# Third LayerNorm by halves of the tokens: first half beside the second half's attention, second half from on-chip tiles

## The edit

ln3 is done in two halves of 1024 tokens. The statistics of the first half are formed during the second half's steps dc 0 to 7 (two reloaded tiles a step); its mean, variance, range and scale are at dc 8 to 10; at dc 10 to 15 its tiles are loaded again, scaled, rounded and stored as fp16 in a new DRAM tensor `qd`, which is loaded straight into the first half's block tiles during the Wo products. The second half's output tiles stay in SBUF (`late`) and are also stored; each is squared and added to the statistics directly behind its residual add. After the last product come the totals, the range, the differences of the first half's blocks (`first_blocks`), and scaling, rounding and blocks of the second half. The barrier and the reload of ln3 are gone; gu2's first products wait block by block. To make room, `blk` becomes `blk0` and `blk1`, ln1 forms its blocks by token half (14 operations on 512 elements for 7 on 1024), and PE sums in fp32 what DVE has added up over the channels, in place of 128 bf16 matmuls with ones.

```diff
+        def third_step(h, dc):
+            if h != 1:
+                return range(0), range(0)
+            start = {10: 0, 11: 2, 12: 5, 13: 8, 14: 11, 15: 14, 16: 16}
+            return (range(2 * dc, 2 * dc + 2) if dc < 8 else range(0),
+                    range(start[dc], start[dc + 1]) if dc >= 10 else range(0))
...
 # PE, gate/up product
+                        if not first and j == 0:
+                            e.wait_ge(S["dve"], at("dve", "ln3", "blk", i, p))
...
 # PE, behind attention()
-            barrier(e, "tensor", "wo")
-            e.wait_ge(S["pool"], at("pool", "ones", "ln3"))
-            ln("ln3", True)
+            e.wait_ge(S["dve"], at("dve", "ln3", "stat", 1, NG - 1))
+            third_total(1, "sum")
+            third_total(1, "ssq")
+            third_flips(1)
+            third_spread(1)
+            e.wait_ge(S["ph_ld"], at("ph_ld", 0))
             phi_columns("ln3")
...
 # DVE
+            def third_stat(h, g):
...
+                    for dst, op in ((SUM3[h], ALU.add), (MAX3[h], ALU.max), (MIN3[h], ALU.min)):
+                        e.tensor_tensor(out=dst, in0=dst, in1=x, op=op).then_inc(
+                            S["dve"], tick("dve", "ln3", "acc", h))
+                e.wait_ge(S["act"], at("act", "ln3", "sq", h, g))
...
+                    e.tensor_tensor(out=SSQ3[h], in0=SSQ3[h], in1=SQ3[h], op=ALU.add).then_inc(
+                        S["dve"], tick("dve", "ln3", "stat", h, g))
+            def first_quant(t):
+                k = 16 + t
+                e.wait_ge(S[f"x3_ld{k % 3}"], at(f"x3_ld{k % 3}", k))
+                scaled(0, X3(k), t)
...
+                rounded(QOUT(t), X3(k), "q0", t)
+            def second_blocks(i):
...
+                for g in (i, i + 8):
+                    scaled(1, X2(g), g)
+                own()
+                rounded(BLK(i, B11, 1), X2(i)[:, 0:512], "b11", i)
+                rounded(BLK(i, T1, 1), X2(i)[:, 512:1024], "b12", i)
+                rounded(blk1[:, i * 3584 + 512:i * 3584 + 1536], X2(i + 8), "b2", i)
+                sums_of_blocks(i, 1)     # four differences of 128x512 fp16
...
 # DVE, in the second half's steps, behind scan_step(h, dc)
+                        sums, quants = third_step(h, dc)
+                        for g in sums:
+                            third_stat(0, g)
+                        if (h, dc) == (1, 8):
+                            third_mean(0)
+                            third_var(0)
+                        if (h, dc) == (1, 9):
+                            third_range(0)
+                        if (h, dc) == (1, 10):
+                            third_scale(0)
+                        for t in quants:
+                            first_quant(t)
...
 # DVE, in the Wo products
+                        if h == 1:
+                            third_stat(1, hc)
...
 # DVE, behind attention()
-            barrier(e, "vector", "wo")
-            ln("ln3", True)
-            quantise("ln3")
-            phi_ready("ln3")
+            third_mean(1)
+            third_var(1)
+            for i in range(3):
+                first_blocks(i)
+            third_range(1)
+            for i in range(3, 6):
+                first_blocks(i)
+            third_scale(1)
+            e.wait_ge(S["ph_ld"], at("ph_ld", 0))
+            tick("dve", "ln3", "phi", n=0)
+            for i in range(8):
+                second_blocks(i)
+                if i in (1, 2):
+                    first_blocks(i + 5)
             gu("gu2", False)
...
 # ACT, behind the conversion that follows product n
+                        for g in third_step(h, i - 1)[0] if i > 0 else ():
+                            third_square(0, g)      # waits for DVE's stat of tile g - 1
...
 # SP
             def gu2(st):
                 def row_a(j):
                     if j < 2:
-                        e.wait_ge(S["dve"], at("dve", "ln3", "blk", 7))
+                        e.wait_ge(S["pe"], at("pe", "att", "mm", 127, 1))
```

More of the change, by code:

```diff
@@ L33 @@
         + [f"zt_ld{i}" for i in range(5)] + [f"re_ld{i}" for i in range(4)]
-        + [f"x2_st{i}" for i in range(4)])
+        + [f"x2_st{i}" for i in range(4)] + [f"x3_ld{i}" for i in range(3)]
+        + [f"qd_st{i}" for i in range(4)] + [f"pb_ld{i}" for i in range(8)] + ["ph_st", "ph_ld"])
 class Count:
@@ L316, in program @@
                         "raw_ld0", "raw_ld1", "raw_ld2", "aw_ld0", "aw_ld1", "xt_ld0", "xt_ld1", "xt_ld2",
-                        "xq_ld0", "xq_ld1", "xq_ld2"]
+                        "xq_ld0", "xq_ld1", "xq_ld2", "x3_ld0", "x3_ld1", "x3_ld2", "ph_ld"]
+               + [f"pb_ld{i}" for i in range(8)]
                + [f"{s}{i}" for s in ("row_ld", "xh_ld", "re_ld") for i in range(4)]
@@ L325, in program @@
                + [f"slot_st{i}" for i in range(8)] + [f"row_st{i}" for i in range(4)],
-               "gpsimd": ["pool"]}
+               "gpsimd": ["pool", "ph_st"] + [f"qd_st{i}" for i in range(4)]}
         def barrier(e, eng, stage):
@@ L507, in re_load, with x3_load @@
                         S[f"re_ld{hc % 4}"], tick(f"re_ld{hc % 4}", h, hc, n=16))
+                def x3_load(k):
+                    g = k if k < 16 else QTILE(k - 16)
+                    if k == 0:
+                        e.wait_ge(S["dve"], at("dve", "att", "mix", 1, 2, NG - 1, 1))
+                        for hc in (12, 13, 14, 15):
+                            e.wait_ge(S[f"x2_st{hc % 4}"], at(f"x2_st{hc % 4}", 0, hc))
+                    elif k >= 19:
+                        e.wait_ge(S["dve"], at("dve", "ln3", "q0", k - 19))
+                    elif k >= 3:
+                        e.wait_ge(S["act"], at("act", "ln3", "sq", 0, k - 3))
+                        e.wait_ge(S["dve"], at("dve", "ln3", "stat", 0, k - 3))
+                    e.dma_start(out=X3(k), in_=x2d[g][:, 0:1024]).then_inc(
+                        S[f"x3_ld{k % 3}"], tick(f"x3_ld{k % 3}", k, n=16))
@@ new lines, in block_load @@
+                def block_load(i):
+                    if i == 0:
+                        for kind in range(2):
+                            e.wait_ge(S["pe"], at("pe", "att", "mm", NUMBER[1, "vk"[kind], NG - 1], 1))
+                        for t in range(12, 16):
+                            e.wait_ge(S[f"qd_st{t % 4}"], at(f"qd_st{t % 4}", t))
+                    if i == 6:
+                        for t in range(2):
+                            e.wait_ge(S["pe"], at("pe", "ln3", "total", 1, "ssq", t))
+                    e.dma_start(out=blk0[:, i * 3584:i * 3584 + 3072].rearrange("p (a s) -> p a s", a=2)[:, :, 0:512],
+                                in_=qd[i].rearrange("p (a s) -> p a s", a=2)).then_inc(
+                        S[f"pb_ld{i}"], tick(f"pb_ld{i}", i, 0, n=16))
+                    e.dma_start(out=blk0[:, i * 3584 + 512:i * 3584 + 1536], in_=qd[i + 8]).then_inc(
+                        S[f"pb_ld{i}"], tick(f"pb_ld{i}", i, n=16))
@@ L517, in attention @@
                             xt_load(16 + g)
+                    if h == 1 and 5 <= m < 51 and m % 3 == 2:
+                        for part, first in zip(third_step(1, m // 3 - 1), (0, 16)):
+                            for k in part:
+                                x3_load(first + k)
+                    if h == 1 and 55 <= m < 61:
+                        block_load(m - 55)
                     if h == 0 and m in (50, 51):
@@ L717, in half_stat, with third_total, third_flips, third_spread @@
                              stop=True).then_inc(S["pe"], tick("pe", "att", "stat", h, which, t))
+            def third_total(h, which):
+                src = {"sum": SUM3, "ssq": SSQ3}[which][h]
+                for t in range(2):
+                    e.matmul(out=pb[FIN_BANK[h, which] + t][:], lhsT=onesf[:], rhs=src[:, PIECE(t)], start=True,
+                             stop=True).then_inc(S["pe"], tick("pe", "ln3", "total", h, which, t))
+            def third_flips(h):
+                e.wait_ge(S["dve"], at("dve", "ln3", "amx", h))
+                e.wait_ge(S["dve"], at("dve", "ln3", "var", h, 1))
+                for i in range(8):
+                    m = e.transpose(out=pb[FIN_BANK[h, "flip"] + i // 4][:, (i % 4) * 128:(i % 4 + 1) * 128],
+                                    in_=MAX3[h][:, i * 128:(i + 1) * 128], identity=eyef[:])
+                    if i % 4 == 3:
+                        m.then_inc(S["pe"], tick("pe", "ln3", "flip", h, i // 4))
+            def third_spread(h):
+                for t in range(2):
+                    e.wait_ge(S["dve"], at("dve", "ln3", "diag", h, t))
+                    e.matmul(out=pb[FIN_BANK[h, "spread"] + t][:], lhsT=onesf[:], rhs=DIAG3[h][:, PIECE(t)],
+                             start=True, stop=True).then_inc(S["pe"], tick("pe", "ln3", "spread", h, t))
             def attention():
-                def product(n, bank, src, ready):
+                def product(n, bank, src, ready, between=None):
                     for t in range(2):
```

(98 more changed lines are left out.)

154 lines of the change are left out of this document (131 added, 23 removed).

## The computation

```python
x = x + 0.5 * ffn(layernorm(x), w_gate_up, w_down)
x = x + attn(layernorm(x), time_decay, time_first, time_mix_*, Wk, Wv, Wr, Wo)
x = x + 0.5 * ffn(layernorm(x), w_gate_up, w_down)

def ffn(x, w_gate_up, w_down):             # w_gate_up 16384x2048, w_down 2048x8192
    h = bitlinear(x, w_gate_up)            # activations rounded to 127/max|x| of their token,
    a, b = split(h, 2)                     # weights rounded to -1, 0, 1 by 0.5 * mean|w|
    return bitlinear(silu(a) * b, w_down)

def attn(x, ...):                          # shifted = x one token earlier
    k = (x * mk + shifted * (1 - mk)) @ Wk.T        # v and r alike; r through a sigmoid
    num, den = decaying sums over the tokens of exp(k) * v and exp(k)
    return (r * num / den) @ Wo.T
```

## Where the time went without the edit

| what | value |
|---|---|
| three timed runs | 6847.9, 6869.48, 7133.73 us (median 6869.48) |
| profiled execution: own time / span | 6849.37 us / 6847.8 us |
| spans of the 8 cores | 6795.4 to 6847.8 us |
| PE / DVE / ACT / POOL busy share | 85% / 66% / 37% / 6% |
| PE busy in tenths, slices 21 to 30 of 40 (171.2 us each) | 9 8 9 9 3 2 9 9 9 9 |
| DVE busy in tenths, same slices | 8 5 5 3 6 8 5 5 5 5 |
| PE clock in tenths, same slices | 9 9 9 9 6 5 9 9 9 9 |

### Its profile

The page is one execution under the profiler, slowest core; times in us unless marked ns, Lnnn a source line. Parts: engine busy times, 40 slices in busy tenths (PEclk is TensorE's granted clock), DMA queues, the critical chain, the costliest instruction groups (busy, mean ns, idle before and its releaser), DMA issues.

```text
span 6847.8 us, 85966 instructions; the slowest of 8 cores (6795.4 to 6847.8 us)
## 1 busy us (share of the span) xinstructions
PE 5814.3 (85%) x26057; PEld 2578.6 (38%) x26057; DVE 4552.2 (66%) x5790; ACT 2499.6 (37%) x3160; POOL 379.5 (6%) x262
## 2 busy tenths in 40 slices
PE   2129999888888889996988993299999999998899
PEld 0014444333333333442433441144444444444344
DVE  3747778888888777658775536855555555587733
ACT  5666665555554000107655642033333333300000
POOL 0000002333333000000000000000000000000000
PEclk6569999999999999997999996599999999999999
DMA  9988886877787769553686462022222222286934
GB/s 322 333 307 291 294 301 205 234 228 233 229 234 218 229 184 260 176 173 131 212 272 194 153 227 104 22 87 88 88 87 87 89 87 87 93 249 179 259 105 133
DMA packets 446291, 1280.90 MB, mean 187 GB/s; under 512 B 41024, under 2 KB 131472, under 8 KB 376208
## 3 DMA queue, kind: packets, MB, share of 16 engines
q1 hardware_dynamic: 239152, 865.34, 39.3%
q10 hardware_dynamic: 206688, 410.06, 19.7%
HBM read 983.74 MB, written 291.50 MB: 186 GB/s over the span
## 4 chain that ended last, share of the span: by engine, by line
PE 56%; DMA 18%; DVE 16%; issue 6%; ACT 3%; ACTq 1%; DVEq 0%; SPq 0%
PE pb L598 32%; PE pb L671 13%; PE pb L725 10%; DMA adn<-wst 5%; DMA wraw<-wgu 4%; DMA gst<-g1d 3%; DVE gst L1123 2%; DVE u L1011 1%; DVE ta L957 1%; ACT wraw L1802 1%; DMA x1d<-otmp 1%; DMA xs<-x_cT 1%; DVE gmax L995 1%; DVE u L1002 1%; DVE sx L1033 1%
## 5 line engine op out<-in xcount | busy, mean ns | idle before, releaser
L598 PE MATMUL pb<-blk,sx 128*128 128x512 f16 x6144 | 1405.7, 381 | 83.9 <-DVE u L1002 44.5
L671 PE MATMUL pb<-qb,aring 128*128 128x512 f16 x6144 | 1356.4, 384 | 91.9 <-DVE qb L1144 35.3
L598 PE MATMUL pb<-blk,tb 128*128 128x512 f16 x4096 | 932.3, 381 | 57.3 <-ACT u L1543 57.0
L598 PE MATMUL pb<-blk,ta 128*128 128x512 f16 x4096 | 930.4, 380 | 2.0 <-DVE cols L934 0.8
L671 PEld LDWEIGHTS pb<-qb,aring 128*128 128x128 fp8e4 x6144 | 604.9, 99 | 843.5 <-issue 138.8
L598 PEld LDWEIGHTS pb<-blk,sx 128*128 128x128 f16 x6144 | 598.4, 98 | 832.3 <-issue 130.8
L598 PEld LDWEIGHTS pb<-blk,tb 128*128 128x128 f16 x4096 | 399.6, 98 | 557.5 <-issue 86.8
L598 PEld LDWEIGHTS pb<-blk,ta 128*128 128x128 f16 x4096 | 399.1, 98 | 496.2 <-issue 24.6
L995 DVE TENSOR_TENSOR gmax<-pb,gmax 128x512 f32<-128x512 f32 x512 | 354.3, 692 | 324.4 <-ACT pb L1500 286.1
L1531 ACT ACTIVATE c<-pb 128x512 f32<-128x512 f32 x256 | 150.0, 594 | 851.7 <-PE pb L598 843.2
L1123 DVE TENSOR_TENSOR gst<-gst,q2t 128x512 f32<-128x512 f32 x512 | 351.0, 686 | 68.5 <-DMA gst<-g1d 67.5
(11 more groups left out here) (202 smaller groups left out, 6553.7 us busy)
## 6 DMA issues: line engine op xcount, KB each, us to landing
raw<-wgu SPq DMA_DIRECT2D x128, 1024.0 KB, 8.8
raw<-wdn SPq DMA_DIRECT2D x128, 1024.0 KB, 6.7
gst<-g1d SPq DMA_DIRECT2D x512, 256.0 KB, 5.1
aring<-adn SPq DMA_DIRECT2D x224, 512.0 KB, 5.1
wraw<-wgu ACTq DMA_DIRECT2D x64, 1024.0 KB, 10.5
wraw<-wgu SPq DMA_DIRECT2D x64, 1024.0 KB, 10.5
g1d<-c ACTq DMA_DIRECT2D x256, 256.0 KB, 4.2
g1d<-u ACTq DMA_DIRECT2D x256, 256.0 KB, 2.4
```

Of the source, the lines that this page charges most:

```text
L598: m = e.matmul(out=pb[bank + p][:], lhsT=w[:, i * 128:(i + 1) * 128], rhs=BLK(i, b, p), start=start and i == 0, stop=stop and i == 7, skip ...
L671: m = e.matmul(out=pb[c][:], lhsT=ARING(n)[:, k * 128:(k + 1) * 128], rhs=QB(p, role, k), start=(k == 0), stop=(k == 31))
```

## A guess before measuring

The prediction took TensorE to set the pace in the attention's second half, and VectorE's ln3 work behind the last Wo product to be wholly on the path. 6850 - 187 + 15 = 6678 us, with scatter 6685, range 6650 to 6740.

## Timing with the edit

The edit saved 2.3% of the run time.

The changed kernel is faster: 0.9767 of the time before, with a 95% interval of 0.974 to 0.9794. Two of its six timed runs, 6702.69 and 6707.0 us, are set against the three shortest before, 6847.9, 6857.78 and 6869.48 us; the plain medians of six, 6991.52 us and 6953.75 us before, are not used for the ratio, because in the other four runs of the changed kernel the cores of one die had a lower granted clock. The profiled execution took 6707.0 us with a span of 6705.0 us; its cores lie at 6674.5 to 6705.0 us.

The account below looks back on a forecast made before the run.

Parts of the forecast that it names:

- 187 us saved: Between the last Wo product and gu2: the stretch falls from 290 to 103 us, so 187 us are saved.
- 290 us before and 103 us after: Behind the last Wo product: ln3 alone for 290 us before; about 106 us less 3 us of early first products after.
- 8.1 were forecast: Behind Wo, each of eight second_blocks: four fp32 operations at 1.225 us, rounding, four fp16 differences; near 8.1 us, together 65 us.
- The way to the scale: Behind Wo: last tile's statistics, totals, variance, range and scale, with six first_blocks between them, about 38 us.
- The loss 15 us: Time given back in the attention's second half by VectorE's added work: 15 us, within 5 to 45.
- the 2.4 us a step: Second half's steps: VectorE idles 2.4 us a step for ScalarE's reciprocal, shrinking when VectorE runs late; 21 to 22 us a step.
- The Wo part: Second half's Wo products: adds and statistics make 6.3 us, beside 6.9 us for each product.
- The feared way to no gain: Second half: ScalarE's squares wait for statistics, delay exponentials; added 128 and 78 us unhidden, about 6870 us; within 2% 0.20.
- 7 us for scatter: Whole kernel: some scatter upward lifts the sum from 6678 to 6685 us.

## Afterwards

### Why the time fell

**The main cause.** Before the change TensorE had no full work between the last Wo product of the attention and the second feed-forward: 311.4 us at the median of the cores, most of it VectorE's statistics and quantisation of 2048 tokens. In the changed kernel this stretch is 125.9 us, 185.5 less. With only the first half's work put back behind the Wo products it was 271.7 us; with only the second half's statistics put back it was 189.0 us. So 146 us are the first half's work, which found VectorE idle beside the attention's products. Against the 185.5 us stand 14 us given back in the second half's steps and 12 in the Wo products: 160 us, of some 6860. The profiled executions differ by 143 us; the other stages scatter by 11 to 16 us each.

The other 40 us can be told only in part. The second half's statistics are worth 63 us by their own run. The trace of the kernel before shows a second gain that no run tested. Behind the barrier VectorE stood still for 46 us in two waits, and for 46 to 50 us on every core. Core 5, first VectorE, then ScalarE's queue and ScalarE:

```profile
4113.70 1.23 DVE L818 CAST xb<-xs 128x2048 bf16<-128x2048 f32 x1 [10.58 <-DMA xs<-x2d]
4150.61 1.23 DVE L818 CAST xb<-xs 128x2048 bf16<-128x2048 f32 x1 [35.69 <-PE pb L561]
...
4107.74 38.75 ACTq L1786 DMA_DIRECT2D xs<-x2d  x8
4146.59 1.91 ACT L1437 ACTIVATE xsq<-xs 128x2048 bf16<-128x2048 f32 x1 [62.72 <-DMA xs<-x2d]
```

10.6 us are the barrier and the first tile's transfer. The 35.7 us have another source: in the program ScalarE issues its eight reloads, each but the first two behind the landing of an earlier one, before it squares the first tile, and VectorE's second tile waits for TensorE's sum of that square. In the changed kernel neither wait is left. On the other side the new statistics are dearer for VectorE: 88 us for 2048 tokens before (its cast to bf16, maximum and minimum of 16 tiles), about 73 us for each 1024 tokens now, since it adds up sum and squares itself. With the small operations now done once for each half, these terms come near the 40 us; the balance was not tested term by term.

**"187 us saved": right in the difference, wrong in both of its terms.** The forecast had 290 us before and 103 us after, where 311.4 and 125.9 us were measured: 21 and 23 us short, and that the two errors cancel is luck. For before, the forecast ended at 4405 us, and the last block was done only at 4409.5; behind it came in line the scaling of the row factors, their turning into columns on TensorE (7 us) and the first products on `ta`. Core 2 of the kernel before, TensorE:

```profile
4411.06 6.95 PE L591 MATMUL pb<-onesf_s,phi 1*128 1x1 f32 x32 [137.23 <-DVE phi L939]
4417.94 7.60 PE L598 MATMUL pb<-blk,ta 128*128 128x512 f16 x24
4425.38 5.34 PE L598 MATMUL pb<-blk,sx 128*128 128x512 f16 x24
```

After, it priced each operation nearly right but put them edge to edge. The trace of the changed kernel, core 1, one pair of tiles in the stretch behind Wo (start, us):

```profile
4233.28 1.36 DVE L1570 TENSOR_SCALAR blk<-late 128x512 f16<-128x512 f32 x3
4234.75 0.42 DVE L1587 TENSOR_TENSOR blk<-blk 128x512 f16<-128x512 f16 x1
...
4236.87 1.23 DVE L1563 TENSOR_TENSOR late<-late,sc 128x1024 f32<-128x1024 f32 x1
4238.20 1.23 DVE L1566 TENSOR_TENSOR late<-late,sc 128x1024 f32<-128x1024 f32 x1
4239.53 1.23 DVE L1563 TENSOR_TENSOR late<-late,sc 128x1024 f32<-128x1024 f32 x1
4240.86 1.23 DVE L1566 TENSOR_TENSOR late<-late,sc 128x1024 f32<-128x1024 f32 x1
4242.19 1.36 DVE L1570 TENSOR_SCALAR blk<-late 128x512 f16<-128x512 f32 x3
```

Each operation waits for the one before and starts 0.10 us behind its end; from one pair's rounding to the next pair's is 8.9 us, where 8.1 were forecast, and eight of them make 6 us. The way to the scale was put at 38 us, with the statistics of the last tile, and took 47, from 4141.3 to 4188.0 us: for the first 12 of these VectorE is still at the statistics of the last two tiles. That the pairs' operations are on the path was tested: without the subtraction of the mean, 16 operations less, the stretch was 20.2 us shorter. The Trainium skill, page "VectorE: DVE Perf Modes", section on the TRN2 errata, gives an fp32 two-tensor add as (N + 151) / 0.96 ns, an estimate of 1224 ns for N = 1024; the 1225 ns of the traces agree.

**"The loss 15 us", all of it in the attention's steps and nothing in the Wo products: this is the step that failed.** 26 us were given back, 14 in the steps and 12 in the Wo products.

The steps' part was sized well: 333.7 to 347.5 us. VectorE was full there to the brim, as forecast. A whole step, core 5 of the changed kernel (length, then busy time of TensorE, its weight loads, VectorE, ScalarE and GpSimd, clock, DMA share, GB/s):

```profile
3838.00:3859.00 21.00, 20.60 (x97) 9.18 (x95) 20.10 (x20) 13.96 (x14) 0.00 (x0) 1.00 0.48 170
```

VectorE is busy for 20.1 us in 21; yet of this step's three products TensorE starts one late, by 0.40 us, where VectorE's first product with v (L1448) has not yet freed the bank:

```profile
3841.66 7.07 PE L826 MATMUL pb<-xv,wb 128*128 128x512 bf16 x32 [0.40 <-DVE sc L1448]
```

The forecast named as slack the 2.4 us a step in which VectorE waits for ScalarE's reciprocal. That was a part of it. VectorE's idle time ahead of its two groups that wait for ScalarE, core 5, before (3659 to 3992 us) and after (3672 to 4019 us):

```profile
L1349 DVE TENSOR_TENSOR sc<-sc,ek 128x1024 f32<-128x1024 f32 x15 | 18.4, 1226 | 47.1 <-ACT ek L1749 47.1
L1322 DVE COPY sc<-cols 128x1 f32<-128x1 f32 x16 | 2.5, 154 | 103.7 <-ACT ek L1736 103.7
```

```profile
L1469 DVE TENSOR_TENSOR sc<-sc,ek 128x1024 f32<-128x1024 f32 x15 | 18.4, 1226 | 11.9 <-ACT ek L2065 10.7
L1442 DVE COPY sc<-cols 128x1 f32<-128x1 f32 x16 | 2.4, 148 | 20.8 <-ACT ek L2052 20.8
```

The wait for the reciprocal fell from 47.1 to 10.7 us. The larger wait, for the exponentials at the start of a step, fell from 103.7 to 20.8 us. The two falls, 119 us, are nearly all of the 124 us of added work. Only in the last steps, with three tiles to round in each, is a product 1.3 us late. About half of the 14 us, 6.6 us on core 5, are TensorE's waits for VectorE; some 6 us more are the fp32 totals, transposes and spread of the first half's statistics, which now stand between TensorE's own products (3 x 1.72 and 0.87 us, start to start); the last 1 to 2 us stay open. That VectorE had no room left was tested: one more operation for 15 of the tiles made the steps 19 us longer.

The Wo part was forecast as nothing, since VectorE's adds and statistics, 6.3 us, fit into a product's 6.9 us. They do fit; it was the weights that came late, a resource that the forecast never looked at. The thirteen loads of Wo weights (`wst`) of core 5, size and median time to landing, before (3992 to 4102 us) and after (4019 to 4138 us):

```profile
wst<-wo SPq DMA_DIRECT2D x13, 1024.0 KB, 10.2
```

```profile
wst<-wo SPq DMA_DIRECT2D x13, 1024.0 KB, 11.7
...
blk<-qd SPq DMA_DIRECT2D x12, 256.0 KB, 14.8
```

For the eight loads from 4055 us on, while the first half's rounded tiles (`blk<-qd`) come in, the median is 14.2 us; from 4028 us on before it was 10.3. With the rounded tiles' loads behind the last product it was 10.9 to 12.1 us on four cores in the same part of Wo. The program has two buffers for `wst`, and a load waits until ScalarE has converted the tile two before it (1.91 us). So a weight comes at best every (landing + 1.91) / 2 us, an estimate of 6.1 us at 10.3, of 8.1 us at 14.2 and of 6.4 to 7.0 us at 10.9 to 12.1; a product takes 6.9 us. Measured, the conversions of core 5 are 6.1 us apart before (4034.98 to 4077.99 us) and 8.6 us after (4063.48 to 4114.97 us). It also explains why without the rounded tiles' loads some cores are free of the loss and some are not. TensorE waits for the converted weights (`wb`), and ScalarE for their transfer. Core 5 of the changed kernel:

```profile
4097.55 1.91 ACT L2021 ACTIVATE wb<-wst 128x2048 bf16<-128x2048 f32 x1 [6.62 <-DMA wst<-wo]
...
4099.71 7.07 PE L826 MATMUL pb<-rq,wb 128*128 128x512 bf16 x32 [2.41 <-ACT wb L2021]
...
4062.00:4100.00 38.00, 33.87 (x157) 15.06 (x156) 26.72 (x27) 13.88 (x10) 0.00 (x0) 1.00 1.01 318
```

In that stretch the DMA engines are busy throughout, at 318 GB/s: weights, residuals, stores of the output, and the rounded tiles on top. They were as full before, without a late weight:

```profile
4028.00:4080.00 52.00, 52.00 (x243) 23.56 (x242) 10.63 (x17) 16.82 (x9) 0.00 (x0) 1.00 1.01 349
```

So there was no room for 3 MB more, which at 349 GB/s take 9 us (an estimate). With the rounded tiles' loads behind the last product, Wo took 112.8 us (four cores) in place of 122.2, two of the four cores at 110.3 us. With VectorE's and ScalarE's statistics away and the loads in place it took 119.8 us. The page "DMA: Bandwidth & Descriptors" of the Trainium skill, section "Rules for kernel authors", says that spreading transfers over the issuing engines brings no bandwidth, as all run on the same 16 DMA engines and interleave. By that page the output's stores, issued from ScalarE, and the loads, issued from SyncE, would compete too; the trace agrees in so far as the engines are full (1.01), and no run here moved the stores.

**The feared way to no gain**, ScalarE's squares holding back its exponentials until nothing is hidden, did not come about. VectorE took on 124 us in the steps and TensorE lost 14. ScalarE does wait for the statistics, 33 us in the steps of core 5, but in time that TensorE does not need.

**The forecast time and its range.** The sum gave 6678 us, and 7 us for scatter made it 6685. Against 6702.69 and 6707.0 us this is 18 to 22 us short by the forecast; the missing 12 us in Wo are over half of that, and the rest is within the scatter of stages that did not change. The range of 6650 to 6740 us holds these two runs but not the median of all six, 6991.52 us. It started from 6850 us, near the shortest run before, and put at 7 us what the runs differ by, although 7133.73 us stood among the three times before. The six runs of the changed kernel reach from 6702.69 to 7451.79 us. So the scatter is the second term that was mis-sized, and by far the larger in microseconds.

### What to carry to other kernels

A stage in which one engine works and TensorE stands is worth splitting by the data that is ready first: here 124 us of VectorE's work cost 14 us once it lay beside products, because it filled time in which VectorE waited. Count, in the stage that receives the work, every resource that comes with it: the operations fitted, the 3 MB of loads among the weights did not. In a chain price an operation by its distance from start to start, not by its busy time. And look first at what the stage waits for: 46 of its 311 us were a start-up in which VectorE waited for one tile and then for a ScalarE that was still issuing loads.

### What the runs showed of the hardware

- Two VectorE operations on 128x1024 fp32 with a wait between them stand 1.33 us apart from start to start (4236.87 to 4240.86 us above). Three without a wait take 3.50 us in all, so they stand 1.14 us apart, less than the 1.225 us of one. In the changed kernel, core 1, the statistics of one tile:

```profile
4142.75 3.50 DVE L1492 TENSOR_TENSOR late<-late 128x1024 f32<-128x1024 f32 x3
```

- With the DMA engines full, a second stream of loads makes the first land later: 1 MB loads landed after 10.3 us (median) alone with the residuals and stores, and after 14.2 us with ten 256 KB loads among them (core 5).
- Taking an added load away can free some cores and not others: with the first half's tiles loaded behind the Wo products two cores had no late weight and two still waited 5.4 and 3.2 us for weights, in the same execution.
